# A fused conditioned attention layer: steps of the transposes, of the last batch's output projections, and of its score banks

## The diff under test

Outside the last batch the transposes of y in steps 6, 11 and 14 move to 5, 9 and 13, and the second transpose of the normalized y moves from step 9 to 11. On VectorE the second part of each projection moves behind the first maximum of its step, and the statistics of x and y move by up to one step. GpSimd scales y before it takes the rest of projection 0, and the DMA queue places the maxima ahead of the second and third part of each projection. In the last batch (LAST_JOBS, LAST_SIDE, LAST_LATE) the output projections of the batch before stand in steps 9 to 12 where they stood in steps 13 to 15. From step 11 of it the four score tiles of a step have a bank each, two of them banks of the maxima, and all four are issued ahead of the product with the values.

```diff
@@ -80,18 +80,26 @@
 FIRST_JOBS = {1: ("xturn", 0, 1, AZ), 2: ("xturn", 1, 1, AZ), 3: ("proj", 0, 1, AZ), 5: ("vproj", 0, 1, AZ),
               6: ("proj", 1, 1, AZ), 7: ("vproj", 1, 1, AZ), 8: ("proj", 2, 1, AZ)}
 
-SIDE = {1: ("yturn", 3, -1), 6: ("yturn", 0, 0), 7: ("hturn", 0, -1), 9: ("hturn", 1, -1),
-        11: ("yturn", 1, 0), 14: ("yturn", 2, 0)}
+SIDE = {1: ("yturn", 3, -1), 5: ("yturn", 0, 0), 7: ("hturn", 0, -1), 9: ("yturn", 1, 0),
+        11: ("hturn", 1, -1), 13: ("yturn", 2, 0)}
+
+LAST_JOBS = {0: ("proj", 3, 0, AZ), 9: ("outp", 0, -1, A), 10: ("outp", 0, -1, Z), 11: ("outp", 1, -1, A),
+             12: ("outp", 1, -1, Z)}
+LAST_SIDE = {1: ("yturn", 3, -1), 5: ("yturn", 0, 0), 6: ("hturn", 0, -1), 7: ("hturn", 1, -1),
+             9: ("yturn", 1, 0), 13: ("yturn", 2, 0)}
+LAST_LATE = {(1, 2): ("proj", 3, 0), (7, 2): ("hturn", 0, -1), (8, 2): ("hturn", 1, -1)}
+
+WIDE_STEP = 11
 
 TURNS = {2: 1, 6: 2, 10: 3, 14: 4}
 
 TURN_OF = {3: 2, 0: 6, 1: 10, 2: 14}
 
-LATE = {(1, 2): ("proj", 3, 0), (6, 0): ("proj", 0, 1), (8, 2): ("hturn", 0, -1), (10, 0): ("proj", 1, 1),
-        (11, 0): ("hturn", 1, -1), (14, 0): ("proj", 2, 1)}
+LATE = {(1, 2): ("proj", 3, 0), (6, 1): ("proj", 0, 1), (8, 2): ("hturn", 0, -1), (10, 1): ("proj", 1, 1),
+        (12, 2): ("hturn", 1, -1), (14, 1): ("proj", 2, 1)}
 LATE_FIRST = {(8, 0): ("proj", 1, 1), (14, 1): ("proj", 2, 1)}
-X_STAT = {(11, 2): (0,), (12, 2): (1,), (13, 0): (2,), (13, 2): (3,), (14, 2): (4,)}
-Y_STAT = {(3, 0): (0,), (3, 2): (1,), (4, 0): (2,), (4, 2): (3,), (5, 0): (4,)}
+X_STAT = {(11, 0): (0,), (11, 2): (1,), (12, 0): (2,), (13, 0): (3,), (14, 2): (4,)}
+Y_STAT = {(2, 2): (0,), (3, 0): (1,), (3, 2): (2,), (4, 0): (3, 4)}
 X_STAT_FIRST = 5
 
 TURN_STEP = 8
@@ -111,23 +119,33 @@
     return (kind, i, b + db) + table[step][3:]
 
 
+def of_loop(b, first, middle, last):
+
+    return first if isinstance(b, int) and b == -1 else last if isinstance(b, int) and b == B - 1 else middle
+
+
+def wide(b, t):
+
+    return isinstance(b, int) and b == B - 1 and t >= WIDE_STEP
+
+
 def job_at(b, step):
 
     if step < 0:
         b, step = b - 1, step + STEPS
-    return work_at(FIRST_JOBS if isinstance(b, int) and b == -1 else JOBS, b, step)
+    return work_at(of_loop(b, FIRST_JOBS, JOBS, LAST_JOBS), b, step)
 
 
 def side_at(b, step):
 
     if step < 0:
         b, step = b - 1, step + STEPS
-    return work_at(SIDE, b, step)
+    return work_at(of_loop(b, SIDE, SIDE, LAST_SIDE), b, step)
 
 
 def late_at(b, step, place):
 
-    return work_at(LATE_FIRST if isinstance(b, int) and b == -1 else LATE, b, (step, place))
+    return work_at(of_loop(b, LATE_FIRST, LATE, LAST_LATE), b, (step, place))
 
 
 def turn_at(b, step):
@@ -374,6 +392,12 @@
         last_ps = [[mx_ps[i][:, k, :] for k in range(KD)] for i in range(2)]
         last_out = [job_ps, st_ps[1]]
 
+        wide_ps = [st_ps[0][:, :], st_ps[1][:, :], mx_ps[1][:, 0, :], mx_ps[1][:, 1, :]]
+
+        def st_bank(b, t, h):
+
+            return wide_ps[h] if wide(b, t) else st_ps[h % ST_BANKS][:, :]
+
         def last_body(b):
 
             return isinstance(b, int) and b == B
@@ -488,8 +512,14 @@
                         pe.wait_ge(part0_ready, NG - 1)
 
                 u = GH * t + h
-                wait(pe, exp_done, UNITS * b + u - ST_BANKS + 1)
-                pe.matmul(st_ps[u % ST_BANKS][:, :], k_rows[0:ROWS_ALL, g, h, c * P:(c + 1) * P],
+                if wide(b, t) and t > WIDE_STEP:
+                    pe.wait_ge(exp_done, UNITS * b + u - GH + 1)
+                elif wide(b, t) and h >= ST_BANKS:
+                    pe.wait_ge(max_done, PAIRS * STEPS * B)
+                    pe.wait_ge(max_split, NG * B)
+                else:
+                    wait(pe, exp_done, UNITS * b + u - ST_BANKS + 1)
+                pe.matmul(st_bank(b, t, h), k_rows[0:ROWS_ALL, g, h, c * P:(c + 1) * P],
                           q_rows[0:ROWS_ALL, g, h, :], start=True, stop=True).then_inc(st_ready, 1)
 
             def pv_step(b, t):
@@ -604,13 +634,17 @@
                     st_unit(b, t, 0)
                     st_unit(b, t, 1)
                     max_turn(b, t)
+                    if wide(b, t):
+                        st_unit(b, t, 2)
+                        st_unit(b, t, 3)
                     pv_step(b, t)
                     max_quad(b, t)
                     if isinstance(b, int) and b == -1 and STEPS - MAX_LEAD <= t < STEPS - 1:
 
                         keep_warm(st_ps[1], WARM_MAX)
-                    st_unit(b, t, 2)
-                    st_unit(b, t, 3)
+                    if not wide(b, t):
+                        st_unit(b, t, 2)
+                        st_unit(b, t, 3)
                     job(t, b)
                     side(t, b)
                     if isinstance(b, int) and b == -1 and t == TURN_STEP:
@@ -641,7 +675,7 @@
 
                     wait(act, pv_done, STEPS * b + t - P_SLOTS + 1)
                 act.wait_ge(st_ready, UNITS * b + u + 1)
-                act.activation(probs[:, t % P_SLOTS, h, :], st_ps[u % ST_BANKS][:, :], ACT.Exp).then_inc(exp_done, 1)
+                act.activation(probs[:, t % P_SLOTS, h, :], st_bank(b, t, h), ACT.Exp).then_inc(exp_done, 1)
 
             def read_job(b, t, half):
@@ -993,8 +1027,8 @@
                     late_job(b, t, 0)
                     stats_at(b, t, 0)
                     split_max(b, t)
+                    max_pair(b, t, 0)
                     late_job(b, t, 1)
-                    max_pair(b, t, 0)
                     stats_at(b, t, 1)
                     max_pair(b, t, 1)
                     late_job(b, t, 2)
@@ -1124,19 +1158,15 @@
                     pool.tensor_copy(mask_now[:, :], mask_col[:, :, bass.ds(b + 1, 1)].rearrange("p c b -> p (c b)")
                                      ).then_inc(now_ready, 1)
 
+                if exists(b - 1):
+                    if not last_body(b):
+                        wait(pool, turned["hturn"], KD * (b - 1))
+                        root(y_vareps, y_rstd, y_stat_ready, y_rstd_ready, b - 1)
+                        scale(y, y_norm, y_negmean, y_rstd, y_rstd_ready, y_norm_ready, b - 1, CH)
                 if not (isinstance(b, int) and b == -1):
                     take_rest(b, 0, 1)
-                if exists(b - 1) and not last_body(b):
-                    wait(pool, turned["hturn"], KD * (b - 1))
-                    root(y_vareps, y_rstd, y_stat_ready, y_rstd_ready, b - 1)
-                if not (isinstance(b, int) and b == -1):
                     take_part2(b, 0, 1)
                 if exists(b - 1):
-                    if last_body(b):
-                        last_norms()
-                    else:
-                        scale(y, y_norm, y_negmean, y_rstd, y_rstd_ready, y_norm_ready, b - 1, CH)
-
                     wait(pool, h_lin_ready, KD * (b - 1))
                     if isinstance(b, int) and b == 1:
                         pool.wait_ge(setup_done, 1)
@@ -1147,6 +1177,8 @@
                     pool.wait_ge(res_loaded, 16 * b)
                     pool.tensor_tensor(x_res[:, :, :], x_res[:, :, :],
                                        ob_row[:, :].unsqueeze(1).broadcast_to((P, CH, D)), ALU.add).then_inc(res_ready, 1)
+                if last_body(b):
+                    last_norms()
                 take_rest(b, 1, 1)
                 take_part2(b, 1, 1)
                 if exists(b + 1):
@@ -1198,7 +1230,7 @@
             sp.wait_ge(maskp_ready, 1)
             sp.dma_start(mask_dram[:, :, :], mask_parts[:, :, :]).then_inc(mask_saved, 16)
 
-            def spread(b, i, db, turns_first):
+            def spread(b, i, db):
 
                 d, n = b + db, NG * (b + db) + i
                 def save(copy, part, ready):
@@ -1210,8 +1242,7 @@
                 if exists(d):
                     save(0, 0, part0_ready)
                     save(1, 0, part0_ready)
-                if turns_first:
-                    place_max(b, i)
+                place_max(b, i)
                 if exists(d):
                     save(2, 1, part1_ready)
                     save(3, 2, part2_ready)
@@ -1226,8 +1257,6 @@
                         sp.dma_start(k_rows[HALF * half:HALF * half + PARTS, i, PAIRS * half:PAIRS * (half + 1), :],
                                      mask_dram[bass.ds(d, 1)].rearrange("a s t -> (a s) t").unsqueeze(1).broadcast_to(
                                          (PARTS, PAIRS, T))).then_inc(rows_filled[i], 16)
-                if not turns_first:
-                    place_max(b, i)
                 if exists(d):
                     sp.wait_ge(copies_saved, 16 * COPIES * (n + 1))
                     for half in range(1 if first and i < 2 else 2):
@@ -1247,14 +1276,14 @@
 
                     wait_apart(sp, maskp_ready, out_ready, 2 * (b - 1))
                     sp.dma_start(x_res[:, :, :], batch_of(x_dram, b - 1)).then_inc(res_loaded, 16)
-                spread(b, 3, 0, True)
-                spread(b, 0, 1, False)
```

(6 more changed lines are left out.)

## The program it belongs to

```
B, T, D, H, TE = (8, 256, 256, 16, 512)     # x itself is (8, 512, 256): T is 512 here
xn = layer_norm(x, norm_w, norm_b)
q = (xn @ q_w + q_b).reshape(Bx, Tx, H, -1)
k = (xn @ k_w + k_b).reshape(Bx, Tx, H, -1)
att = jnp.einsum('bnhl,bmhl->bnmh', q, k)
mask = src_mask.reshape(Bx, 1, Tx, 1)
att = att + (1.0 - mask) * -1000000.0
att = jax.nn.softmax(att, axis=2)
v = ((xn @ v_w + v_b) * src_mask[:, :, None]).reshape(Bx, Tx, H, -1)
y = jnp.einsum('bnmh,bmhl->bnhl', att, v).reshape(Bx, Tx, Dx)
e = jax.nn.silu(emb) @ emb_w + emb_b
scale, shift = jnp.split(e[:, None, :], 2, axis=2)
h = layer_norm(y, sb_norm_w, sb_norm_b) * (1.0 + scale) + shift
h = jax.nn.silu(h) @ out_w + out_b
return x + h
```

## The kernel as it stood

| what | value |
| --- | --- |
| time, median of three runs | 550.46 us (549.0 to 550.89) |
| the profiled execution, its time and its span | 549.22 us, 547.5 us |
| TensorE matmul busy | 512.8 us (94%) |
| VectorE busy | 418.6 us (76%) |
| ScalarE busy | 370.7 us (68%) |
| GpSimd busy | 196.0 us (36%) |
| TensorE busy from 248 to 310 us | 60.71 of 62.00 us |
| TensorE busy from 496 to 520 us | 19.39 of 24.00 us |
| TensorE busy from 520 to 547.5 us | 21.78 of 27.50 us |

### Profiler output for the unedited kernel

How to read it: one execution, slowest core, us unless ns; L and a number is a source line. 1 busy time by engine, 2 the same in 40 slices (tenths; PEclk the granted TensorE clock), 3 DMA queues, 4 the chain that set the end, 5 groups by cost and what they waited for, 6 DMA issues and landing times.

```text
span 547.5 us, 10035 instructions
## 1 busy us (share of the span) xinstructions
PE 512.8 (94%) x2840; PEld 191.4 (35%) x2843; DVE 418.6 (76%) x661; ACT 370.7 (68%) x674; POOL 196.0 (36%) x240
## 2 busy tenths in 40 slices
PE   7698999899999999999999999999999999988796
PEld 3343333233334333433333333433333333422243
DVE  6587777777887878877887878787887878787425
ACT  2305877677867788587867788587867788576751
POOL 4544213425334333425333333425333333124003
PEclk9988999999999999999999999999999999999999
DMA  5633343333324343434424343433324333520011
GB/s 135 219 114 97 98 122 95 110 93 112 115 85 152 106 123 86 137 99 113 116 82 152 106 123 83 136 104 110 117 82 147 107 88 84 161 84 22 1 55 61
DMA packets 55050, 57.95 MB, mean 106 GB/s; under 512 B 12376, under 2 KB 42200, under 8 KB 55024
## 3 DMA queue, kind: packets, MB, share of 16 engines
q1 hardware_dynamic: 54480, 56.84, 35.5%
q10 hardware_dynamic: 544, 0.79, 0.4%
HBM read 36.35 MB, written 21.00 MB: 105 GB/s over the span
## 4 chain that ended last, share of the span: by engine, by line
PE 72%; DVE 9%; issue 7%; ACT 6%; DMA 2%; SPq 2%; ACTq 1%; POOL 0%; DVEq 0%; POOLq 0%
PE pv_ps L511 21%; PE st_ps L492 17%; PE mx_ps L466 11%; PE job_ps L549 8%; DVE negmax L820 7%; ACT probs L644 4%; PE job_ps L556 3%; PE job_ps L569 3%; PE mx_ps L594 2%; PE mx_ps L476 2%; PE mx_ps L599 1%; PE st_ps L410 1%; DMA qk_dram<-qk_parts 1%; ACT h_tanh L692 1%; SPq L1186 1%
## 5 line engine op out<-in xcount | busy, mean ns | idle before, releaser
L820 DVE TENSOR_REDUCE negmax<-mx_ps 128x2 f32<-128x1024 f32 x256 | 301.5, 1220 | 89.6 <-PE mx_ps L466 89.3
L644 ACT ACTIVATE probs<-st_ps 128x512 f32<-128x512 f32 x512 | 278.2, 597 | 115.1 <-PE st_ps L492 112.2
L492 PE MATMUL st_ps<-q_rows,k_rows 115*128 115x512 bf16 x512 | 160.5, 384 | 7.6 <-ACT probs L644 5.1
L511 PE MATMUL pv_ps<-probs,v_rows 128*32 128x512 f32 x1024 | 136.4, 605 | 0.0
L1077 POOL TENSOR_TENSOR qk_rest<-qk_full,qk_parts 128x512 f32<-128x512 f32 x31 | 35.9, 1159 | 223.7 <-ACT qk_parts L656 223.7
L466 PE MATMUL mx_ps<-k_rows,q_rows 51*128 51x512 bf16 x512 | 79.3, 383 | 8.2 <-DMA k_rows<-qk_dram 4.3
L492 PEld LDWEIGHTS st_ps<-q_rows,k_rows 115*128 115x128 bf16 x512 | 39.5, 97 | 113.6 <-ACT probs L644 78.8
L549 PE MATMUL job_ps<-x_norm_t,w_qk 128*128 128x512 f32 x116 | 59.3, 604 | 0.0
L466 PEld LDWEIGHTS mx_ps<-k_rows,q_rows 51*128 51x128 bf16 x512 | 16.9, 94 | 114.7 <-issue 64.3
L1086 POOL TENSOR_TENSOR qk_parts<-qk_rest,qk_parts 128x512 bf16<-128x512 f32 x31 | 36.0, 1160 | 32.5 <-DVE qk_parts L894 20.6
L511 PEld LDWEIGHTS pv_ps<-probs,v_rows 128*32 128x32 f32 x1024 | 20.1, 108 | 34.5 <-issue 30.8
(11 more groups left out here) (112 smaller groups left out, 381.4 us busy)
## 6 DMA issues: line engine op xcount, KB each, us to landing
qk_dram<-qk_parts SPq DMA_DIRECT2D x128, 128.0 KB
q_rows<-qk_dram SPq DMA_DIRECT2D x124, 96.0 KB
k_rows<-qk_dram SPq DMA_DIRECT2D x124, 96.0 KB
x_in<-in_x SPq DMA_DIRECT2D x16, 256.0 KB, 3.0
x_res<-in_x SPq DMA_DIRECT2D x8, 512.0 KB, 3.9
out<-out_sb SPq DMA_DIRECT2D x16, 256.0 KB, 2.6
w_e<-in_L_cond_emb_w SPq DMA_DIRECT2D x1, 1024.0 KB, 5.8
k_rows<-mask_dram SPq DMA_DIRECT2D x64, 6.0 KB
```

The source lines that it names most:

```text
L492: pe.matmul(st_ps[u % ST_BANKS][:, :], k_rows[0:ROWS_ALL, g, h, c * P:(c + 1) * P], q_rows[0:ROWS_ALL, g, h, :], start=True, stop=True).th ...
L511: mm = pe.matmul(pv_ps[VW * h:VW * (h + 1), :], v_rows[:, c, g * GH + h, :], probs[:, t % P_SLOTS, h, :], start=(c == 0), stop=(c == CH - ...
L644: act.activation(probs[:, t % P_SLOTS, h, :], st_ps[u % ST_BANKS][:, :], ACT.Exp).then_inc(exp_done, 1)
L820: dve.tensor_reduce(by_pair[:, :, j, c], mx_ps[j][:, :, :], AXIS_X, ALU.max, negate=True).then_inc(max_done, 1)
```

## Forecast, written ahead of the run

The prediction took TensorE to bound the middle batches, busy 60.71 of 62.00 us. From 550.46 us it took 5.2 us for seven batches and net 1.3 us for the last, giving 544.0 us, range 541.0 to 548.3 us.

## On the chip

The kernel now needs 1.5% less time.

The changed kernel took 541.24 us (median, 541.04 to 541.83) against 550.21 us for the kernel before (the median of four executions here, where the 550.46 us of the table before are that of three), measured on the same chips; the ratio is 0.9845 with a 95% interval of 0.9825 to 0.9866, so 9.0 us less. The page after differs little: the matmuls' busy time is the same, and it fills a larger share of a shorter span.

What follows compares the result with a forecast made beforehand.

Steps and rivals of the forecast that it cites:

- Waits before the turn and for y go away in the middle batches: Steps 6 and 14: y's transpose a step ahead covers TensorE's waits, 6.1 us for the last maximum, 1.7 us for y.
- 5.2 us over seven batches: Batches ahead of the last: shorter TensorE waits at the turns gain about 0.75 us each, 5.2 us in all.
- VectorE's bunched read of y and split is covered by the value products: VectorE: read of y (0.42 us and reciprocal) and split (two of 0.28 us) nearly all covered by 1.06 us of products.
- the slower kernel that the prediction named as its strongest rival: VectorE delays scores 0.4 us at three turns, h 1 us in step 13: about 559 us; chance of slower 0.05.
- In the last batch the last three intervals shrink from 9.41 to 6.9 us: Last batch's final three steps: four banks and no projection let them go at ScalarE's 2.30 us pace, 2.5 us less.
- The projections moved to steps 9 to 12 give back 1.2 us: Last batch: moved projections, partly filling idle time, and another side turn before step 10 cost 1.2 us, leaving net 1.3 us.

## Review

### Why the prediction was right in direction, and where its terms were off

The time fell by 9.0 us to 541.24 us, where 6.5 us and 544.0 us were forecast; the time lies only 0.24 us inside the lower end of the range from 541.0 to 548.3 us. By the two traces, whose spans differ by 8.2 us, the gain has three parts: 4.4 us from the seven batches ahead of the last, 3.0 us from the last one, and 0.8 us from the tail behind its products.

In what follows an interval is the time from the start of one step's value products on TensorE to that of the next step's.

The largest part comes from the transposes of y that moved ahead of the turns of the maxima (the transposes of the finished maxima). They now stand where TensorE had waited about 0.36 us for the last maximum. With two of them alone put back the kernel took 551.99 us, 10.7 us more; of each middle batch's loss of 1.5 us, 0.76 us are the two intervals that had gained, and most of the rest is a longer wait for y. With only the middle batches left in their new order it took 545.26 us where the kernel before took 549.32 us, 4.1 us less. VectorE's and the DMA queue's new order in the middle batches was never run without the transposes' new steps, so whether the gain needs it stays open.

- *Waits before the turn and for y go away in the middle batches.* Right for the turn. TensorE's wait for the last maximum before a turn fell from 6.1 to 0.4 us. The interval in which a turn falls takes 4.07 or 4.08 us, whether a transpose of y stands in it (from step 5 to 6 after) or not (before), and the interval that the transpose left fell from 3.81 to 3.42 us. The wait for y fell from 1.7 us to nothing too, but this brought no time: it stood between steps 15 and 0, and that interval grew from 4.58 to 4.70 us.
- *5.2 us over seven batches.* Somewhat too much; 4.4 us. In batches 2 to 5 two intervals gained 0.38 us each, and two lost: from step 12 to 13 by 0.23 us and from 15 to 0 by 0.12 us, net 0.41 us. The first fits ScalarE: with the second transpose of the normalized y in step 11, its tanh of 0.64 us falls into step 12, where the copy of y (0.59 us) already stands, and the interval becomes 3.78 us, which is also what 8 to 9 takes in both kernels with the same pair; no run isolates this. In the second a new wait took the place of the wait for y: the output projection waits 0.2 us for the addition that empties its bank, which now comes later in VectorE's step, behind a conversion that moved there and the moments of x. Batch 0, which has no batch before it and so no normalized y to transpose or outputs to project, gained 1.69 us.
- *VectorE's bunched read of y and split is covered by the value products.* Right where they were put: they end 0.14 us before the scores need them, so the slower kernel that the prediction named as its strongest rival did not come about, and the output projection of step 13 did not wait for h. It is no general truth: with the transposes back in steps 6 and 14 and VectorE's other new places kept, the read of y came last in a chain behind a conversion and the moments of x, the scores waited 1.0 us for it in each of six batches, and the kernel was slower than before.
- *In the last batch the last three intervals shrink from 9.41 to 6.9 us.* Right in kind, too small: 6.05 us. I had priced three full steps at 2.30 us, from a row of the kernel with two banks. With four banks ScalarE takes 1.96 us for four exponentials, and it starts those of a step while the products of the step before are still to come, so the last products wait only for what is left.
- *The projections moved to steps 9 to 12 give back 1.2 us.* This is the term that was off most for its size. The intervals from step 10 to 13 grew by 0.37 us in all, and 0.32 us of that, from 10 to 11, isn't the projections': with four banks and the projections in steps 13 to 15 that interval is as long (3.32 us), and with two banks and the projections moved it is 2.88 us, against 2.99 us before. In step 11 of the changed kernel two more score tiles are issued ahead of the products. With two banks the moved projections give back nothing (8.85 us from 10 to 13, 8.96 us before). The one in step 9 is free in any case, as its interval is 4.08 us in both kernels. With four banks the projections add 0.95 us to the intervals from 10 to 13 where they stand now, and added 3.15 us to those from 13 to 16 where they stood. The gain needs both halves. Summed from step 10 to 16 the batch takes 18.37 us with neither, 17.57 us with four banks alone, 17.18 us with the moved projections alone, 15.37 us with both: 0.8 and 1.2 us alone, 3.0 us together. (The batch with neither also has its transposes in the old steps.) Without projections two banks still hold a step at 2.88 us, and with projections in the way four banks do too, at 2.92 to 3.35 us.
- *Nothing was forecast for the tail.* GpSimd's new order was in the diff, and the sum had no term for it. It puts the last normalization behind the addition to x. This frees VectorE's first operation on h from running beside that addition, 0.69 us in place of 1.48 us; with the normalization put ahead again the tail went back from 16.5 to 17.3 us. But it holds only because the projections end early. With the whole last batch back in its old order the x for that addition comes late, the normalization waits behind it, and the tail took 20.1 us (548.08 us in all); with the normalization ahead of the addition as well it took 17.3 us (545.26 us). With the projections alone put back in steps 13 to 15 it took 20.3 us (547.03 us). So undoing the order of the last batch cost 6.8 us, of which 3.0 us is its own and 3.6 us the tail.

The total was closer than its terms: the middle batches were priced 0.8 us too high, the last batch 1.7 us too low, and 0.8 us of the tail was not priced.

### What to carry to other kernels

A step in which a chain across engines sets the interval (here the maxima, their turn and the products, 4.08 us) can have free room on the engine that is otherwise the bottleneck. There a transpose of 0.44 us cost nothing, and one step later it cost 0.38 us. More buffers and less work in the same stretch can be worth more together than the sum of each alone (3.0 us against 0.8 and 1.2 us), so price them together. And when an in-order queue is reordered, ask for each piece that now stands ahead what it waits for: an addition that waits for a late load holds up everything behind it.

### What the runs showed of the hardware

A VectorE operation with both inputs in SBUF (128x512, float32) took 0.69 us by itself and 1.48 us beside a GpSimd addition, and it ended 0.56 us after the addition had; two operations of VectorE reading PSUM took 1.03 us in the same addition and 1.00 us without it. The Trainium skill, "SBUF — State Buffer", section "SBUF: two separate sides", describes the port pair that VectorE and GpSimd share as an exclusive lock, for which a VectorE operation with two SBUF inputs contends with a GpSimd operation that reads SBUF; the one that starts second is blocked until the first has ended. The trace agrees: the operation that was slowed is of that kind, started second and ended after the addition, and the ones reading PSUM weren't slowed. Those are also of another kind of operation, with one tensor as input, and no run here separates the two.

With the last batch in its old order and a wait of 3.4 us in the tail, TensorE's granted clock was 0.68 of full speed in the next 4 us, which is part of the time at the lower of its two levels, and its eight transposes took 1.97 us. In the changed kernel, with a wait of 0.20 us there, the clock stayed at 1.00 and they took 1.23 us. So long a wait isn't needed for it: with two banks in the last batch TensorE waited 0.96 us before the last products and 0.80 us behind them, and the clock was 0.72 from 525 to 531 us, where the changed kernel, with waits of 0.57 and 0.80 us, kept 1.00.
